# Cross-attention on one core: the value products of two key tiles side by side in TensorE's order

**Profiler page.** One profiled execution on the slowest core, in us unless ns is written; L12 is line 12 of the kernel. 1 busy time (PEld: TensorE's weight loads), 2 busy tenths in 40 slices (PEclk: granted clock), 3 DMA queues, 4 the chain that ended last, 5 costly groups with the idle time before them and its releaser, 6 DMA issues.

```text
span 1284.6 us, 22857 instructions
## 1 busy us (share of the span) xinstructions
PE 1253.4 (98%) x8636; PEld 598.3 (47%) x8636; DVE 1087.4 (85%) x1972; ACT 982.5 (76%) x1894; POOL 418.0 (33%) x351
## 2 busy tenths in 40 slices
PE   8999999999999999999999999999999999999987
PEld 7644544444444454444544454444544445444323
DVE  6799789898889878998789978889788987899942
ACT  5367788777887778877787777877788777887885
POOL 5652205442072510816026340543307251021301
PEclk9999999999999999999999999999999999999999
DMA  6667273825645264732739237373463617362100
GB/s 182 199 157 175 56 159 96 150 101 101 153 93 126 86 131 123 142 87 86 144 106 185 86 78 159 95 150 102 96 158 79 124 34 136 118 133 37 35 1 17
DMA packets 49334, 143.67 MB, mean 112 GB/s; under 512 B 13604, under 2 KB 16164, under 8 KB 49220
## 3 DMA queue, kind: packets, MB, share of 16 engines
q1 hardware_dynamic: 34248, 101.94, 35.4%
q0 software_dynamic: 14832, 40.27, 12.5%
q10 hardware_dynamic: 144, 0.00, 0.0%
HBM read 87.84 MB, written 53.35 MB: 110 GB/s over the span
## 4 chain that ended last, share of the span: by engine, by line
PE 88%; DVE 6%; ACT 4%; issue 2%; POOL 0%; DVEq 0%; POOLq 0%; ACTq 0%
PE psum L1198 29%; PE psum L1164 27%; PE psum L1070 9%; PE psum L1125 7%; PE psum L1102 6%; DVE mx L919 5%; PE psum L1077 2%; PE psum L1145 2%; PE psum L1091 2%; ACT probs L808 2%; ACT probs L817 2%; PE psum L1132 1%; PE psum L1207 1%; PE psum L1115 1%; PE psum L1082 1%
## 5 line engine op out<-in xcount | busy, mean ns | idle before, releaser
L919 DVE TENSOR_REDUCE mx<-psum 128x1 f32<-128x512 f32 x1536 | 970.3, 683 | 123.6 <-PE psum L1070 123.2
L808 ACT ACTIVATE probs<-psum 128x512 f32<-128x512 f32 (+1 forms) x1592 | 838.0, 600 | 192.0 <-PE psum L1164 190.1
L1164 PE MATMUL psum<-qrys,keys 50*128 50x512 f32 (+1 forms) x1592 | 548.7, 437 | 6.6 <-ACT probs L808 5.8
L1070 PE MATMUL psum<-keys,qrys 48*128 48x512 f32 x1536 | 528.2, 437 | 5.1 <-DVE negT L952 1.5
L1164 PEld LDWEIGHTS psum<-qrys,keys 50*128 50x128 f32 (+1 forms) x1592 | 253.2, 181 | 413.8 <-ACT probs L808 377.3
L1198 PE MATMUL psum<-probs,vals 128*17 128x512 f32 (+1 forms) x3328 | 437.9, 598 | 3.5 <-ACT probs L817 1.0
L1070 PEld LDWEIGHTS psum<-keys,qrys 48*128 48x128 f32 x1536 | 241.9, 185 | 24.2 <-DVE mx L919 8.0
L586 POOL TENSOR_TENSOR high<-whole,zero 128x1604 fp32r<-128x1604 f32 (+1 forms) x21 | 53.2, 2535 | 480.4 <-ACT whole L758 450.7
L1198 PEld LDWEIGHTS psum<-probs,vals 128*17 128x17 f32 (+1 forms) x3328 | 55.1, 95 | 135.8 <-issue 107.2
L615 POOL TENSOR_TENSOR rstd<-mv,eps 128x1 f32<-128x1 f32 x32 | 6.5, 203 | 286.6 <-DVE mv L970 215.5
L1102 PE MATMUL psum<-ctxT,wparts 128*128 128x402 f32 (+1 forms) x384 | 87.5, 363 | 3.9 <-DVE negT L952 3.7
(11 more groups left out here) (104 smaller groups left out, 633.6 us busy)
## 6 DMA issues: line engine op xcount, KB each, us to landing
keys<-kparts SPq DMA_DIRECT2D x62, 401.0 KB, 9.1
vunits<-v_stage SPq DMA_DIRECT2D x8, 1768.0 KB, 6.0
vals<-vunits SPq DMA_DIRECT2D x32, 442.0 KB, 4.9
keys<-kparts SPq DMA_DIRECT2D x62, 200.5 KB, 8.0
kparts<-high POOLq DMA_DIRECT2D x15, 802.0 KB, 8.2
kparts<-whole POOLq DMA_DIRECT2D x15, 802.0 KB, 10.2
ctx_in<-in_ctxT SPq DMA_DIRECT2D x7, 1604.0 KB, 6.7
qrys<-qparts SPq DMA_DIRECT2D x62, 128.0 KB, 9.1
```

The lines of the kernel that those rows point to most:

```text
L808: act.activation(probs[0:rows, s % PBUFS, h * BANK:(h + 1) * BANK], s_bank[n % SBANKS][0:rows, :], ACT.Exp, scale=SCALE).then_inc(probs_re ...
L919: dve.tensor_reduce(mx[u % 2][:, i, p, t, c:c + 1], bank, AX.X, ALU.max).then_inc(dve_took, 1)
L1070: mm = pe.matmul(bank, qrys[g][rows, p, t * P:(t + 1) * P], keys[g][rows, p, c * BANK:(c + 1) * BANK], start=True, stop=True)
L1164: pe.matmul(s_bank[n % SBANKS][0:w, :], keys[g][rows, p, kt * P:kt * P + w], qrys[g][rows, p, :], start=True, stop=True).then_inc(scores_r ...
```

**Starting point.**

| | before |
|---|---|
| median of 3 runs (lowest to highest) | 1293.39 us (1289.35 to 1296.94) |
| the profiled execution's own time | 1286.38 us |
| its span in the profile | 1284.6 us |
| TensorE matmul busy | 1253.4 us (98%) |
| VectorE busy | 1087.4 us (85%) |
| ScalarE busy | 982.5 us (76%) |
| mean granted TensorE clock | 0.999 |
| chain that ended last | PE 88%, DVE 6%, ACT 4% |
| one exponential, mean (L808, x1592) | 600 ns |
| one row maximum, mean (L919, x1536) | 683 ns |

**Reference program.**

```python
q_ = (q @ Wq + bq).reshape(b, lq, N_HEAD, qh)
k_ = (k @ Wk + bk).reshape(b, lv, N_HEAD, qh)
v_ = (v @ Wv + bv).reshape(b, lv, N_HEAD, vh)
scores = jnp.einsum('bqhd,bkhd->bhqk', q_, k_) / np.sqrt(qh)
attn = jax.nn.softmax(scores, axis=-1)
out = jnp.einsum('bhqk,bkhd->bqhd', attn, v_).reshape(b, lq, V_DIM)
x = q + out @ Wo + bo
return (x - mean(x)) / jnp.sqrt(var(x) + LN_EPS) * ln_g + ln_b
```

**Patch.** The order of the work of two tiles `s` and `s + 1` on TensorE and, to match, on ScalarE is another, and the gaps' items are dealt out in another way (eight maxima and one extra in two tiles, as before). Both products with the values now stand at the end of the pair, behind the first two scores of tile `s + 2`. Only where the first of the two tiles is the last of its unit does its `times_v` stand earlier, ahead of these scores. No computation is added or taken away, and buffers stay as they were.

```diff
-GAPS = [(1, "extra", 1, 1), (1, 1, 1, 2)]
+GAPS = [(1, 1, 1, "extra", 1), (1, 1, 1, 1)]
...
+            exps(0, 0)
+            exps(0, 1)
             for s in range(0, plan.wide_from, 2):
-                exps(s, 0)
-                exps(s, 1)
-                evacuate(s, 1)
                 exps(s, 2)
                 exps(s, 3)
-                copy_out(s - 1)
                 exps(s + 1, 0)
+                evacuate(s, 3)
                 exps(s + 1, 1)
                 exps(s + 1, 2)
+                exps(s + 1, 3)
                 copy_out(s)
-                exps(s + 1, 3)
+                if s + 2 < plan.wide_from:
+                    exps(s + 2, 0)
+                    exps(s + 2, 1)
+                copy_out(s + 1)
...
+            scores(0, 0)
+            scores(0, 1)
             for s in range(0, plan.wide_from, 2):
-                scores(s, 0)
-                scores(s, 1)
+                scores(s, 2)
                 items(s, 0)
+                scores(s, 3)
                 items(s, 1)
-                scores(s, 2)
+                scores(s + 1, 0)
                 items(s, 2)
-                scores(s, 3)
                 items(s, 3)
-                times_v(s - 1)
-                scores(s + 1, 0)
+                scores(s + 1, 1)
+                items(s, 4)
+                scores(s + 1, 2)
                 items(s + 1, 0)
-                scores(s + 1, 1)
+                scores(s + 1, 3)
                 items(s + 1, 1)
-                scores(s + 1, 2)
-                items(s + 1, 2)
-                times_v(s)
-                scores(s + 1, 3)
-                items(s + 1, 3)
+                if s % KTILES == KTILES - 1:
+                    times_v(s)
+                if s + 2 < plan.wide_from:
+                    scores(s + 2, 0)
+                    items(s + 1, 2)
+                    scores(s + 2, 1)
+                    items(s + 1, 3)
+                else:
+                    items(s + 1, 2)
+                    items(s + 1, 3)
+                if s % KTILES != KTILES - 1:
+                    times_v(s)
+                times_v(s + 1)
...
```

More of the change, by code:

```diff
@@ L851, in _ @@
                 exps_of_pair(s, 1)
-                copy_out(s - 1)
+                if s > plan.wide_from:
+                    copy_out(s - 1)
             copy_out(TILES - 1)
@@ L1247, in _ @@
                 scores_of_pair(s, 1)
-                times_v(s - 1)
+                if s > plan.wide_from:
+                    times_v(s - 1)
             times_v(TILES - 1)
```

**Forecast.** It took TensorE to bound the loop before, and the change to close a loop through ScalarE: 0.3 us lost on some 200 pairs make 60 us, so 1353 us, range 1305 to 1390, slower 0.79.

**After the run.** New time over old: 1.163, so slower.

| | before | after |
|---|---|---|
| median of 4 runs (lowest to highest) | 1293.34 us (1289.35 to 1296.94) | 1507.66 us (1490.53 to 1510.90) |
| ratio to before, 95% interval | | 1.163 (1.154 to 1.173) |
| the profiled execution's own time, its span | 1286.38, 1284.6 us | 1506.35, 1504.6 us |
| mean granted TensorE clock | 0.999 | 0.951 |

The change makes the kernel slower by about 214 us, far outside the spread of either kernel's runs. From the page of after: busy time by engine, the granted clock in 40 slices (9 is 0.9 or more), the chain by engine, and three groups of instructions (busy us, mean ns of one, idle time before them and what ended it).

What follows compares the result with a forecast made beforehand.

Steps and rivals of the forecast that it cites:

- That TensorE bounds the loop before, and that other engines wait for it: Loop before the change: TensorE 98% busy, 6.06 us per pair with a value projection; ScalarE and VectorE wait for it.
- That TensorE's part would shrink by 0.2 to 0.35 us a pair: TensorE: three stretches a pair become two and the second value product loses its switch, 0.2 to 0.35 us less.
- the sum: Pair with a value projection, timed from the start of times_v(s): the next times_v starts at 6.5 us, against 6.06 before.
- That the slack towards ScalarE goes and closes a loop: With two probs buffers, exponential (s+2, 0) waits for times_v(s), behind score (s+2, 1), which needs exponential (s+1, 2)'s bank.
- The sum's 3.85: ScalarE: starts again at 2.4 us after times_v(s) starts and has done three exponentials by 3.85.
- That a pair loses 0.3 us on average, 60 us in all: Whole loop: value projection pairs 6.5 for 6.06, key about 0.4 more, output 0.3, no extra 0.2; some 200 pairs.
- the other side: Rival: ScalarE's results come early, TensorE hardly stalls, saved switches give 200 x 0.3 = 60 us, 1235 us; faster 0.15.

**Why the prediction had the direction and not the size.**

The main cause of the outcome is that the new order holds TensorE up twice over, at two places of nearly equal weight. It puts each score product next to a maximum (a product whose row maximum VectorE takes) on the same half of the array: with one more maximum taken early, so that neighbours fall on different halves again, the kernel took 1393.1 us instead of 1507.7. And it takes ScalarE's slack away by putting both value products of a pair of tiles behind the scores ahead: with these products apart and the halves as in the change it took 1384.8 us. With both undone it took 1309.7, where the kernel before took 1288.2 beside it. The two gains, 115 and 123 us, are more than the 198 us of both edits together, so the two places share a part of the loss. The slower TensorE clock is a third part and mostly a consequence of these: with both undone the granted clock was back at 0.998 or 0.999 in three of four runs.

**That TensorE bounds the loop before, and that other engines wait for it: right.** Before the change the pair with a value projection was 6.06 us of TensorE's work, end to end. With the value products apart and the halves balanced it was 6.02 us in the median.

**That TensorE's part would shrink by 0.2 to 0.35 us a pair: this step failed.** The prediction counted 0.12 us a product and 0.19 per stretch between value products or projections, whatever the halves. The runs show another rule. Scores and maxima use half of the array's rows each, and products on different halves run side by side: after the change two scores on the two halves start together at 714.20, and the maximum that stands between them in the program only with the other one at 714.53. So the fuller half sets a stretch: two products on it gave 0.66 us, three 0.91, four 1.14, which is about 0.18 fixed and 0.24 for each. Before, six products were three and three. The new order made them four and two, at the same number of products. On the way from the last score ahead to the value products the same thing took 0.65 us where 0.43 is enough with the halves balanced. These are the terms that were mis-sized: the sum put about 0.9 us for the six products and 0.4 from the last score ahead to the next value products, and they measured 1.14 and 0.65. The forecast sum gave the pair with a value projection 6.5 us, it took 7.04, and with the halves balanced 6.57. The Trainium skill, "TensorEngine Tiling (Array Packing)", Key Properties, states that different tiles of the array run their weight loads and products in parallel; the trace agrees, with the two scores that start at the same time. The saving of the merged value products was real but small, 2 x 0.98 = 1.96 us apart and 1.84 to 1.85 us together.

**That the slack towards ScalarE goes and closes a loop: right, but not through the probs buffers.** The prediction let the first exponential of tile s+2 wait for the value product of tile s, for want of a third buffer. In its own sum the wait ends at 1.05 us and the two exponentials behind it at 2.1, ahead of the 2.4 at which the next score lets ScalarE go on, so it set no term. With a third probs slot for two of the heads the wait was gone and the pair stayed at 7.04 us: ScalarE then idled behind those exponentials, 1.61 us, because the next score stands behind both value products in TensorE's order. (The sum's 3.85 for the end of three exponentials that start at 2.4 should be 3.96 by its own intervals; the projection, at 4.35, ends later either way.) What closes the loop by the traces are the three score banks and the order: a late exponential frees the bank of the last score ahead, that score stands before the value products, and these stand before the next score. With every exponential cut to half its columns, halves balanced and value products together, the pair with a value projection fell by 0.43 us, from 6.57 to 6.14, so ScalarE does lie on this path. A fourth score bank, which would isolate the banks, was not tried.

**That a pair loses 0.3 us on average, 60 us in all: far too small.** At the full clock pairs with a value or key projection lost 0.93 to 0.98 us, and over the loop a pair lost 1.0 us on average, the lower clock included. The halves are not all of it: with them balanced the pair with a value projection lost 0.51 us, where about 0.4 was forecast, one with nothing extra 0.4 where 0.2 was, and the kernel was still at 1393 us, 40 above the 1353 forecast.

**The clock had no term.** Of the profiled execution about 143 us ran at 1.2 GHz, and before the change only the last 2 us. Two runs of the changed kernel with clocks of 0.967 and 0.950 took 1490.5 and 1510.9 us, 20.4 us for 0.017; by that, an estimate, the step from full clock to 0.951 is 20.4 x 0.049 / 0.017 = 59 us of the 214. It fell mostly around pairs that have no extra item, where TensorE waits for a bank at every score, and with products apart and halves balanced the clock was 0.998 in the profiled run. Not all of it comes from the new order: ahead of the loop, where the program is that of before, the fall from 61 us on put off the first score by 5.5 us, and of two traces of one kernel, that with the value products apart, one has this fall (first score at 77.9 us) and one has not (71.9). The Trainium skill, "TensorE: Matmul & The Clock Gate", Part 1, states that the clock has two levels, 1.2 and 2.4 GHz, and follows how busy the engine was. The windows agree on the levels, with 0.50 and 1.00; that it follows how busy the engine was no row here shows, as TensorE's rows were busy 6.00 of 6.00 us at 0.50 and 5.68 of 6.00 at 1.00. The profile's busy share would not have warned of the fall, as it stayed at 98%.

**That TensorE might hardly stall and gain 60 us, the other side: it did not come.** Even with the halves balanced, the value products standing together left the kernel 8% slower.

About 21 us stay open. With products apart and halves balanced, the pairs with a value projection are back, but those without an extra item took 5.22 us where they had 4.98, and those with half a value projection 5.56 where they had 5.29. In the rows of one without an extra item the last three scores each wait for an exponential and start 0.49 us apart (530.96, 531.45, 531.94), so ScalarE paces them there. The items are dealt out in another way and the extra stands elsewhere; which of these costs was not tried.

**What to carry to other kernels.**

Where products use parts of the array, count the work of a stretch by its fullest part, and check after every reordering of a loop that neighbours still fall on different parts; here a shift of one item early in the loop was worth 115 us, nearly as much as taking the value products apart (123 us). Before putting two long blocks of TensorE side by side, see what can feed the engines behind it meanwhile: with three banks of scores ScalarE ran dry here, 1.40 us a pair, and as the last score ahead of the blocks waits for ScalarE, the loop is closed. Do not read a high busy share as a bound engine; compare the distance between starts of the same work.

**What was not expected of the hardware.**

Scores on different halves start together although a product on an already busy half stands between them in the program: in the kernel with products apart and halves unbalanced the two scores of a stretch of four fill one row of 0.50 us (645.12, x2), which is the time of one score, and the stretch took 0.66 us as with alternating halves before, 0.67. And the clock fell to 0.50 at a time when no TensorE idle time stood in the windows (6.00 us busy in 6.00).
